# Two more of the last eight expert-pair weights get buffers of their own, and the x tiles change place

## The diff under test

Pairs 4 and 5 of the last round get buffers of their own as well (10 and 11): 2048 columns at the end of `BIG`, and `small`, a float32 view of `stack`, which holds routing data until the last `decode` step. Pairs 3 and 4 are loaded before SyncE's wait for the stored `XN`, pair 2 after it as before, and pair 5 after the last `decode` step. They leave the reloads of the last round. To clear the end of `BIG`, the two `xt` tiles go into `R1`, and what lay behind them moves down. The w1 and w2 loads of an early buffer now count on one semaphore.

```diff
-        wbuf += [R1[:, 2048:4096], state_more[:, :, :].rearrange("p u n -> p (u n)")]
+        wbuf += [R1[:, 2048:4096], state_more[:, :, :].rearrange("p u n -> p (u n)"), BIG[:, 30720:32768], small]
...
-        xt = [BIG[:, B1 + 3072 + 128 * u:B1 + 3200 + 128 * u] for u in range(2)]
-        yo = [BIG[:, B1 + 3328 + 128 * s:B1 + 3456 + 128 * s] for s in range(RING)]
-        b2s = [BIG[0:3, B1 + 4352 + 128 * s:B1 + 4480 + 128 * s].bitcast(BF).rearrange("w (a d) -> w a d", a=2)
+        xt = [R1[:, 1024 + 128 * u:1152 + 128 * u] for u in range(2)]
+        yo = [BIG[:, B1 + 3072 + 128 * s:B1 + 3200 + 128 * s] for s in range(RING)]
+        b2s = [BIG[0:3, B1 + 4096 + 128 * s:B1 + 4224 + 128 * s].bitcast(BF).rearrange("w (a d) -> w a d", a=2)
                for s in range(RING)]
-        B2 = B1 + 4352 + 128 * RING
+        B2 = B1 + 4096 + 128 * RING
...
-        EARLY = (2, 3)
+        EARLY = (2, 3, 4, 5)
...
                 b = RING + EARLY.index(s)
-                return b, G(f"{name}_{b}"), 16 * (f + 1)
+                return b, G(f"early_{b}"), 32 * (f + 1)
...
             last = ROUNDS - 1
-            load_w1(last, EARLY[1])
-            load_w2(last, EARLY[1])
+            for s in EARLY[1:3]:
+                load_w1(last, s)
+                load_w2(last, s)
             e.wait_ge(*S.at("xn_stored", 16))
             e.wait_ge(*LNS[f].at("transposed", 8))
             load_w1(last, EARLY[0])
...
+            e.wait_ge(*S.at("decode", 8))
+            load_w1(last, EARLY[3])
+            load_w2(last, EARLY[3])
             for s in range(2):
                 reload_w1(RING + s, s, 1)
```

More of the change, by code:

```diff
@@ L203, in macaron @@
                  for c in (B0, B0 + 1024, B1 + 3072)]
-        assert B2 + 1024 <= 32768
+        assert B2 + 1024 <= 30720
         xg = [R1[:, 128 * s:128 * s + 128] for s in range(RING)]
```

## What the kernel has to compute

```python
x = x + 0.5 * ffn(layernorm(x), gate_w, gate_b, w1, b1, w2, b2)
x = x + mamba(layernorm(x), ...)
x = x + 0.5 * ffn(layernorm(x), gate_w, gate_b, w1, b1, w2, b2)

def ffn(x, ...):                       # x: 4096 tokens x 128, 64 experts, top 3, capacity 64
    top_l, top_i = top_k(x @ gate_w + gate_b, 3)
    gates = softmax(top_l)
    ...                                # buf: [64 experts, 64 rows, 128]
    h = gelu(einsum('ecd,edh->ech', buf, w1) + b1[:, None, :])     # w1: [64, 128, 512]
    y = einsum('ech,ehd->ecd', h, w2) + b2[:, None, :]             # w2: [64, 512, 128]
    ...                                # rows of y, times their gates, added to their tokens
```

## The kernel as it stood

| | |
|---|---|
| median of three runs | 843.13 us (841.8 to 844.93) |
| profiled execution | 842.77 us |
| its span | 841.1 us |
| TensorE busy | 682.8 us (81%) |
| VectorE busy | 604.6 us (72%) |
| GpSimd busy | 492.1 us (59%) |
| ScalarE busy | 442.2 us (53%) |
| moved by DMA | 155.47 MB, mean 185 GB/s |
| weight loads in the two expert layers | 128 loads of 512 KB |

### Profiler output for the unedited kernel

One profiled execution on the slowest core, in us unless ns is written; L12 is line 12 of the kernel. 1 busy time (PEld: TensorE's weight loads), 2 busy tenths in 40 slices (PEclk: granted clock), 3 DMA queues, 4 the chain that ended last, 5 costly groups with the idle time before them and its releaser, 6 DMA issues.

```text
span 841.1 us, 27712 instructions
## 1 busy us (share of the span) xinstructions
PE 682.8 (81%) x11706; PEld 414.8 (49%) x11706; DVE 604.6 (72%) x1052; ACT 442.2 (53%) x917; POOL 492.1 (59%) x308
## 2 busy tenths in 40 slices
PE   7548999867557888989898998978979539999858
PEld 3534555447325445545464545545535434555547
DVE  7983444335937999999999999999878973444425
ACT  2302443331669887979798796976632203443420
POOL 3005555530027888998989899899981005555520
PEclk9869999987868899999999999999996758999989
DMA  8996998516245362633516262541005905997537
GB/s 278 394 320 200 316 329 284 198 61 261 62 153 184 108 208 95 194 112 111 195 67 208 84 203 95 171 148 49 3 4 201 393 7 180 328 332 255 185 105 313
DMA packets 92101, 155.47 MB, mean 185 GB/s; under 512 B 7315, under 2 KB 32541, under 8 KB 90704
## 3 DMA queue, kind: packets, MB, share of 16 engines
q1 hardware_dynamic: 87568, 141.40, 49.9%
q0 software_dynamic: 4416, 12.39, 4.0%
HBM read 112.02 MB, written 41.99 MB: 183 GB/s over the span
## 4 chain that ended last, share of the span: by engine, by line
PE 54%; DVE 18%; issue 9%; POOL 8%; another core or an unknown queue 4%; DMA 3%; ACT 3%; SPq 1%; DVEq 0%; POOLq 0%; ACTq 0%
PE ps L872 11%; DVE BIG L1195 7%; PE ps L544 6%; PE ps L518 6%; POOL BIG L1234 5%; PE ps L894 5%; PE ps L528 4%; PE ps L908 4%; PE ps L810 2%; DMA BIG<-y_dram 2%; PE ps L570 2%; PE ps L439 2%; PE ps L815 2%; PE ps L486 1%
## 5 line engine op out<-in xcount | busy, mean ns | idle before, releaser
L1234 POOL TENSOR_TENSOR BIG<-BIG,R 128x1024 f32<-128x1024 f32 x128 | 307.0, 2426 | 31.2 <-DVE BIG L1195 30.6
L1195 DVE TENSOR_TENSOR_SCAN BIG<-BIG,ps 128x1024 f32<-128x1024 f32 x128 | 286.5, 2271 | 11.4 <-POOL BIG L1234 6.2
L872 PE MATMUL ps<-BIG,stack 64*32 64x128 f32 x8192 | 153.2, 280 | 30.2 <-DVE BIG L1195 27.1
L872 PEld LDWEIGHTS ps<-BIG,stack 64*32 64x32 f32 x8192 | 117.8, 108 | 104.7 <-DVE BIG L1195 79.4
L1077 ACT ACTIVATE BIG<-BIG,An 128x510 f32<-128x510 f32 x192 | 125.8, 708 | 4.4 <-DVE BIG L1195 4.3
L734 POOL DMA_INDIRECT R<-xn_dram,tok_idx x64 | 65.4, 1021 | 90.7 <-DVE row_idx L672 70.9
L748 POOL DMA_INDIRECT y_dram<-BIG,row_idx x64 | 64.8, 1013 | 83.1 <-PE ps L508 39.9
L696 DVE COPY BIG<-ps 128x128 f32<-128x128 f32 x64 | 18.4, 288 | 94.1 <-remote 62.3
L894 PE MATMUL ps<-BIG,fold 128*32 128x512 f32 x512 | 71.7, 627 | 14.8 <-POOL BIG L1234 14.3
L384 ACT ACTIVATE BIG<-ps 128x128 f32<-128x128 f32 x64 | 17.0, 267 | 123.0 <-PE ps L508 75.8
L390 ACT ACTIVATE BIG<-BIG 128x512 f32<-128x512 f32 x64 | 40.2, 629 | 69.0 <-DVE BIG L688 63.1
(11 more groups left out here) (165 smaller groups left out, 1011.3 us busy)
## 6 DMA issues: line engine op xcount, KB each, us to landing
BIG<-in_L_ffn_w SPq DMA_DIRECT2D x120, 512.0 KB
dt_dram<-state_more SPq DMA_DIRECT2D x16, 1024.0 KB, 6.9
BIG<-dt_dram SPq DMA_DIRECT2D x48, 256.0 KB
BIG<-y_dram SPq DMA_DIRECT2D x18, 512.0 KB, 9.0
R<-c_dram SPq DMA_DIRECT2D x32, 256.0 KB
y_dram<-zeros SPq DMA_DIRECT2D x3, 2048.0 KB, 16.3
y_dram<-zeros SPq DMA_DIRECT2D x6, 1024.0 KB, 8.5
xn_dram<-R POOLq DMA_DIRECT2D x2, 2048.0 KB, 11.5
```

The costliest lines, as they stand in the source:

```text
L872: last = nc.tensor.matmul(ps[CW * slot:CW * slot + CW, 2 * (st % 2) + b, :] .rearrange("p (g s k) -> p k g s", g=2, k=4)[:, k], dT[q % 2][ ...
L1195: nc.vector.tensor_tensor_scan(state[st % 3], dA[:, st % 6].rearrange("p b g t -> p (b g t)"), ps[:, u:u + 2, :].rearrange("p b n -> p (b ...
L1234: nc.gpsimd.tensor_tensor(prod[st % RP], state[st % 3].rearrange("p (b g t) -> p b g t", b=2, g=2), Cf[q % 2][:, 2 * gp:2 * gp + 2].rearra ...
```

## Expected

The prediction took TensorE, not the weights, to limit the expert pairs. Its sum was 843.1 + 1.5 (first layer's gathers) + 0.5 (second layer's) - 0.5 (fewer reloads) = 844.6 us, range 840.5 to 848.5.

## Measured

New time over old: 1.0042, so close to no change.

The change makes the kernel a little slower. The changed kernel takes 847.11 us (median of 29 runs) against 843.47 us for the kernel before (29 runs): a ratio of 1.0042, 95% interval 1.0024 to 1.0060, or 3.6 us. A ratio here is an estimate over the runs of both kernels without the few slow ones (over 1.5% above the fastest of their kernel), and not the quotient of the two medians, from which it can differ by up to 0.15%.

The account below looks back on a forecast made before the run.

Parts of the forecast that it names:

- Weights are not what the loop waits for: Expert pairs' loop: TensorE is the limit, so two pairs fewer in the last reloads give 0 us, at most 1 a layer.
- The megabyte ahead of the gathers: First layer, before the first gathers: one more megabyte on full DMA engines takes about 3 us at some 347 GB/s.
- The strongest way to the other side: Loop slowed unseen by full DMA engines; fewer loads give 2 us or more per layer, 838 us; faster by over 0.5%: 0.15.
- The xt tiles in their new place cost nothing: Move of the xt tiles: claimed to change no amount of work, with no term in the sum.
- the loss at the first gathers: Start of each expert loop: added loads delay the gathers TensorE waits for, 1 to 2 us first layer, 0 to 1 second.

## Looking back

### Why the prediction was right, and its sum too small

**How near it was.** Forecast were 844.6 us, 1.5 us more than before, and no change by the half per cent. The kernel took 847.11 us against 843.47 us, 3.6 us more, ratio 1.0042. That is inside the range of 840.5 to 848.5 us, and the direction and place of the loss were right, but the loss is over twice the sum's. That it stayed within the half per cent is in part luck: the interval reaches from 1.0024 to 1.0060.

**The main cause.** The weights of the added early pair 5 are loaded at the last decode step of the routing, just when the expert loop gathers its first token rows. The 1 MB load and the first gathers share the DMA engines, the gathers land later, and TensorE, which limits the loop from its first pair on, starts late, and in the first layer at half clock. With this load moved behind the first two reloads of the ring, and all else as changed, the kernel took 842.96 us against 841.57 us before, ratio 1.0007 (0.9981 to 1.0033), and 1.0016 (0.9985 to 1.0046) when repeated; the changed kernel has 1.0042 (1.0024 to 1.0060). With twice the load at that place it took 852.06 us against 840.90 us, ratio 1.0120 (1.0085 to 1.0156). The intervals of the changed kernel and of the one with this load moved back overlap; it is the doubled load, with nothing added ahead of the gathers, that sets the cause clear of the noise.

**Weights are not what the loop waits for: right.** The prediction gave about nothing for the two reloads that leave the last round (0.5 us in its sum, for both layers), because no wait that it lists for TensorE is for a weight load and the DMA engines stand nearly idle from 18 us before the loop ends. With both added loads behind the first reloads, so that only the relief was left, the kernel took 842.11 us against 841.57 us, ratio 1.0004 (0.9972 to 1.0036). No run shows the 0.5 us, and none is fine enough to exclude it.

**The megabyte ahead of the gathers: right in the queues, not seen in the time.** The prediction had pair 4's early load keep the DMA engines full some 3 us longer in the first layer. With pair 5's load moved back and pair 4's left in place, their share from 66 to 70 us was 0.84, against 0.18 before, some 2.6 us of full load more. Yet this kernel's ratios were 1.0007 and 1.0016, with both intervals across 1.

**The strongest way to the other side: not seen.** Full DMA engines might have slowed the loop in ways that the waits do not show, and fewer loads would then have given 2 us or more back in each layer. In the kernel with only the relief left, no such gain came out; 4 us in all would be a ratio of 0.995, below its interval. A smaller gain, up to 2.4 us, is not excluded.

**The xt tiles in their new place cost nothing: right, as far as the runs can tell.** Every variant had the new layout, also the ones whose ratio was 1.0004 and 1.0007. With the new buffers used in the second layer alone, the first layer's fourth pair started its first product 11.11 us after the last decode step, against 11.03 us in the kernel before; the ratio was 1.0011 (0.9976 to 1.0046).

**The step that was too small: the loss at the first gathers, put at 1 to 2 us in the first layer and 0 to 1 us in the second.** The prediction counted the wait alone. In the profiled execution of the changed kernel the first transpose came 2.65 us later behind the last decode step in the first layer (5.86 against 3.21 us). What it left out is what TensorE does after a wait: its granted clock was 0.59 and 0.56 from 70 to 78 us, where it was 1.00 before, and the first two pairs' first products took 1.98 us instead of 1.08 us. The first pair's first product came 2.7 us later behind that step (7.55 against 4.82 us), the fourth pair's 4.9 us later (15.93 against 11.03 us). That the clock makes this difference is borne out by the changed kernel with ten more filling matmuls, which kept the clock up: there the first transpose came after 6.28 us, later still, and the fourth pair's first product after 13.44 us, sooner. In the second layer the delay of the fourth product was 1.05 us (12.50 against 11.45 us), and in a second profiled execution of the same kernel the two delays were 5.7 and 2.5 us. The granted clock of 0.5 is the lower of TensorE's two levels, 1.2 GHz against 2.4 GHz. The Trainium skill, "TensorE: Matmul & The Clock Gate", part 1, says that the chip sets this clock by how busy TensorE has been; the rows agree, since it fell after the waits for the gathers and came back once the pairs ran without gaps.

**Why 3.6 us and not 6.** The delays of the two layers add up to 5.9 and 8.2 us in the two profiled executions of the changed kernel, and the medians beside them differ by 3.6 and 2.4 us (ratios 1.0042 and 1.0043). In the first layer part of this is that the delay depends on when the routing ends. The full DMA queues ahead of the gathers empty at a time that the routing does not set: in two profiled executions of the kernel with pair 5's load moved back the routing ended at 67.42 and at 65.16 us, and the fourth product started 11.09 and 13.56 us later, which is 78.51 and 78.72 us by the clock. An execution whose routing is late anyway loses less, and one whose routing is early shows a long delay that is in part no loss. By the clock, the first layer's fourth product starts at 77.5 to 79.1 us in the five profiled executions without pair 5's load beside the gathers (mean 78.3), and at 80.2 to 82.1 us in the five with it, one of them with 2 MB (mean 81.2), which is 2.9 us later. In the second layer, counted from the last decode step, the mean is 11.3 us without the load (four executions) and 12.9 us with 1 MB (five), 1.5 us more. The sum, 4.4 us, is an estimate from single executions of several kernels, and near the 3.6 us measured.

**What stays open.** The share of the clock in the timed loss was not settled. In the changed kernel, ten more filling matmuls kept the clock at 0.95 and 1.00 through the wait and brought the fourth product 2.5 us forward, yet the ratio to the kernel before was 1.0078 (1.0044 to 1.0111), not lower, and the trace does not say why. And pair 5 alone early, which started both loops as late as the whole change (15.92 and 12.48 us), had a ratio of only 1.0013 (0.9992 to 1.0034), where the changed kernel timed beside it had 1.0043 (1.0019 to 1.0068). So pair 4's megabyte, ahead of the zeroing in the first layer, may have a part in the loss too; the kernel with pair 5's load moved back still has pair 4's in place and leaves it at most 0.33% or 0.46%, by its two intervals.

### What to carry to other kernels

A load that is taken out of a loop has to go somewhere, and its new place can be dearer than the old one: look for the next small transfer on the path that is issued beside it. Here nothing waited for the loads in the loop, and the DMA engines stood nearly idle for its last 18 us, while TensorE waited for the gathers at its start. Where a matrix engine is waiting for such a transfer, count its slower clock after the wait as well as the wait, for in this kernel's first layer a first transpose 2.65 us late became a fourth product 4.9 us late.

### What the runs showed of the hardware

- A load delays small gathers that are issued right behind it by some microseconds. In the second layer, where the DMA engines were idle before, the first gathered rows were transposed 5.60 us after the last decode step with 1 MB loading and 5.80 us with 2 MB. Without a load it was 4.59 us in the kernel before, where the filling matmuls stood in front at the lower clock, and 3.23 us in the kernel with pair 5's load moved back, where they ran in part at the full clock. So the rows can be there after 3.2 us, and the fillers hid part of the delay.
- The second megabyte shows in the gathers that follow: with 2 MB the second pair's rows were transposed after 7.59 us, and the fourth product started after 17.00 us instead of 12.50 us. The Trainium skill, "DMA: Bandwidth & Descriptors", section on queues, rings and completion order, says that each DMA engine takes turns between the queues it has work for, packet by packet. The second gather agrees: it was issued from 697.69 us, behind the start of the last of the four loads (697.54 us), and its rows were transposed at 703.47 us while the engines still moved 375 GB/s (share 1.05 from 703 to 704 us, 0.59 in the next). So it did not wait for all of the load. The first gather cannot tell, since half of the second megabyte was issued behind it.
- SyncE itself can be held up when the DMA engines are full. Pair 5's two loads took 1.53 and 1.22 us to issue in the first layer of the changed kernel, behind pair 4's load and the zeroing, 2.15 and 1.30 us in its second profiled execution, and 0.37 and 0.47 us in the second layer, where the engines were idle. A full share alone does not do it: without pair 4's early load they took 0.37 and 0.68 us in the first layer, at a share of 1.03.
- Filling matmuls can hold the clock through a wait: with 24 of them (7.65 us) the granted clock was 0.95 and 1.00 from 70 to 78 us and a pair's first product took 1.08 us, where with 14 (4.88 us) it was 0.59 and 0.56 and 1.98 us. The kernel's time did not fall by it.
